# Attention bias loads split between two queues, and small TensorE products in another order

### What does this kernel compute?

```python
# layer 0: top-2 of 8 experts for each of the 4,096 rows
gates, idx = jax.lax.top_k(probs, TOPK)
hid = jax.nn.relu(jnp.einsum('nd,edf->nef', h_flat, exp_w1) + exp_b1)
eout = jnp.einsum('nef,efd->ned', hid, exp_w2) + exp_b2
y = jnp.einsum('ned,ne->nd', eout, combine)
...
# layer 2: 16 heads of 8 features, S = 32
scores = jnp.einsum('bhqd,bhkd->bhqk', q / math.sqrt(HEAD_DIM), k)
scores = scores + attention_bias                 # (128, 16, 32, 32)
scores = jnp.where(src_mask, -jnp.inf, scores.astype(jnp.float32))
probs = jax.nn.softmax(scores, axis=-1).astype(v.dtype)
ctx = jnp.einsum('bhqk,bhkd->bhqd', probs, v)
```

### What does the change do?

Only 16 tiles' bias is loaded early on SyncE. The other 16 tiles' bias is loaded from ScalarE's queue, one batch's 64 KB for each of 64 expert tiles, in two halves with a semaphore each; GpSimd masks each half when it has landed. In `context` the batch becomes the inner loop. In `scores` the batch becomes the inner loop too, and the head group turns with it, so that neighbouring products differ in both.

```diff
-    EARLY = NT - 8
+    EARLY = NT - 16
+    LATE = (NT - EARLY) // 2
...
-        def tile_pipeline(eng, step):
+        def tile_pipeline(eng, step, beside=None):
...
+            cut = 2 * LATE if beside else 0
+            for c in range(2 if beside else 0):
+                with eng.Fori(c * LATE, (c + 1) * LATE) as j:
+                    for q in range(4):
+                        step(Place(j, q), True, True, True, True)
+                        beside(j, q, c)
+            with eng.Fori(cut, (LIST - 3) // 4) as j:
...
-            with sp.Fori(0, NT - EARLY) as j:
-                for q in range(4):
-                    load(Place(j, q + 1), 4)
-                    store(Place(j, q - 2))
-                    load_bias(EARLY + j, q, ld_late)
-            with sp.Fori(NT - EARLY, (LIST - 7) // 4) as j:
+            with sp.Fori(0, (LIST - 7) // 4) as j:
                 for q in range(4):
                     load(Place(j, q + 1), 4)
                     store(Place(j, q - 2))
...
-            pool.wait_ge(ld_late, 16 * BT * (NT - EARLY))
-            with pool.Fori(0, NT - EARLY) as t:
-                masked(t + EARLY)
+            for c in range(2):
+                pool.wait_ge(ld_late[c], 16 * BT * LATE)
+                with pool.Fori(EARLY + c * LATE, EARLY + (c + 1) * LATE) as t:
+                    masked(t)
...
-            tile_pipeline(act, step)
+            def late_bias(j, q, c):
+
+                load_bias(act, EARLY + j, q, ld_late[c])
+
+            tile_pipeline(act, step, late_bias)
...
-                for b in range(BT):
-                    for j in range(HJ):
+                for r in range(HJ):
+                    for b in range(BT):
+                        j = (b + r) % HJ
                         lo = s * P + b * S
                         ins = pe.matmul(PS[S * b:S * b + S, j, 0:P], QT[32 * j:32 * j + 32, lo:lo + S],
...
-                for b in range(BT):
-                    for j in range(HJ):
+                for j in range(HJ):
+                    for b in range(BT):
                         ins = pe.matmul(bank(f"C{s}", g)[S * b:S * b + S, j * GV:(j + 1) * GV], PT[:, j, b * S:b * S + S], VB[:, s % 2, b, j, :],
```

More of the change, by code:

```diff
@@ L201, in build @@
         W = [ctx.enter_context(nc.psum_tensor(f"W{i}", [P, 512], F32)) for i in range(4)]
-        ld_first = sem("ld_first"); ld_angles = sem("ld_angles"); ld_rest = sem("ld_rest"); ld_exp_b = sem("ld_exp_b"); ld_x0 = sem("ld_x0"); ld_x = sem("ld_x"); ld_ids = sem("ld_ids"); ld_tab = sem("ld_tab"); ld_exp = sem("ld_exp"); ld_bias = sem("ld_bias"); ld_late = sem("ld_late"); ld_mask = sem("ld_mask")
+        ld_first = sem("ld_first"); ld_angles = sem("ld_angles"); ld_rest = sem("ld_rest"); ld_exp_b = sem("ld_exp_b"); ld_x0 = sem("ld_x0"); ld_x = sem("ld_x"); ld_ids = sem("ld_ids"); ld_tab = sem("ld_tab"); ld_exp = sem("ld_exp"); ld_bias = sem("ld_bias"); ld_late = [sem(f"ld_late{c}") for c in range(2)]; ld_mask = sem("ld_mask")
         st_wu = sem("st_wu"); ld_wsel = sem("ld_wsel"); out_done = [sem(f"out_done{i}") for i in range(2)]
@@ L295, in tile_pipeline @@
             step(Place(-1, 3), True, True, True, True)
-            with eng.Fori(0, (LIST - 3) // 4) as j:
+            cut = 2 * LATE if beside else 0
[5 more added lines that the diff above has]
+            with eng.Fori(cut, (LIST - 3) // 4) as j:
                 for q in range(4):
@@ L348, in build, with load_bias @@
         bias_view = a["fside_Bx16xSxS_0"].rearrange("b h q k -> b q h k")
+        def load_bias(eng, t, b, loaded):
+            eng.dma_start(BIAS[S * b:S * b + S, bass.ds(t, 1), :, :].rearrange("p o h k -> p (o h) k"),
+                          bias_view[bass.ds(t * BT + b, 1), :, :, :].rearrange("o q h k -> (o q) h k")).then_inc(loaded, 16)
         @block.sync
@@ L399, in _ @@
             sp.dma_start(maskb[:, :, :], a["mask_Bx1xSxS_bk0"].rearrange("(t b) o q k -> (b o q) t k", b=BT)).then_inc(ld_mask, 16)
-            def load_bias(t, b, loaded):
-                sp.dma_start(BIAS[S * b:S * b + S, bass.ds(t, 1), :, :].rearrange("p o h k -> p (o h) k"),
-                             bias_view[bass.ds(t * BT + b, 1), :, :, :].rearrange("o q h k -> (o q) h k")).then_inc(loaded, 16)
             with sp.Fori(0, EARLY) as t:
                 for b in range(BT):
-                    load_bias(t, b, ld_bias)
+                    load_bias(sp, t, b, ld_bias)
             sp.wait_ge(pads_ready, 1)
```

### Where does the old version spend its time?

How to read it: one execution, slowest core, us unless ns; L and a number is a source line. 1 busy time by engine, 2 the same in 40 slices (tenths; PEclk the granted TensorE clock), 3 DMA queues, 4 the chain that set the end, 5 groups by cost and what they waited for, 6 DMA issues and landing times.

```text
span 569.6 us, 17956 instructions
## 1 busy us (share of the span) xinstructions
PE 425.1 (75%) x5519; PEld 338.3 (59%) x5520; DVE 366.9 (64%) x1086; ACT 305.2 (54%) x536; POOL 325.6 (57%) x385
## 2 busy tenths in 40 slices
PE   2232233415999988999995069999999999999980
PEld 1121222315888787888885036668776767778750
DVE  3488888586444433444440478999889998766563
ACT  2533141302666555666662036676788888877660
POOL 7777667774778962400004888777768654332340
PEclk9999999999999999999996578999999999999996
DMA  4699777732454333221211111100001100000001
GB/s 122 137 297 169 148 150 144 145 103 61 121 135 114 78 79 78 66 72 55 60 44 41 41 38 36 31 22 25 26 17 31 35 12 21 21 4 20 13 27 37
DMA packets 119607, 40.92 MB, mean 72 GB/s; under 512 B 86734, under 2 KB 113730, under 8 KB 119554
## 3 DMA queue, kind: packets, MB, share of 16 engines
q1 hardware_dynamic: 112939, 29.09, 23.0%
q0 software_dynamic: 5232, 10.77, 6.2%
q10 hardware_dynamic: 1383, 0.34, 0.3%
HBM read 27.90 MB, written 12.27 MB: 71 GB/s over the span
## 4 chain that ended last, share of the span: by engine, by line
PE 61%; DVE 16%; issue 8%; SPq 5%; POOL 4%; ACT 2%; DMA 2%; DVEq 1%; POOLq 0%
PE W L1472 12%; PE PS L1481 10%; PE W L1542 5%; PE W L1583 5%; PE W L1592 5%; PE W L1561 4%; PE PS L1401 3%; PE W L1551 3%; PE W L1506 3%; PE PS L1531 2%; DVE xn L942 2%; PE PS L1465 2%; DMA X<-x_dram 2%; POOL ROOM L602 2%; PE W L1519 1%
## 5 line engine op out<-in xcount | busy, mean ns | idle before, releaser
L1472 PE MATMUL W<-EXP,hid 128*128 x568 | 81.5, 287 | 10.3 <-issue 6.3
L1159 DVE TENSOR_TENSOR hid<-PS,B1E 128x512 f32<-128x512 f32 x71 | 49.1, 692 | 60.4 <-PE PS L1481 44.9
L1472 PEld LDWEIGHTS W<-EXP,hid 128*128 128x128 f32 x568 | 69.5, 193 | 22.7 <-issue 21.9
L556 POOL DMA_INDIRECT expert_in_rows<-ROOM,pos_g x64 | 64.7, 1011 | 26.3 <-issue 19.2
L1481 PE MATMUL PS<-ROOM 128*128 128x128 f32 x568 | 77.7, 281 | 0.9 <-ACT ROOM L778 0.9
L782 ACT ACTIVATE hid<-hid 128x512 f32<-128x512 f32 x71 | 44.7, 630 | 54.8 <-DVE hid L1159 53.9
L1481 PEld LDWEIGHTS PS<-ROOM 128*128 128x128 f32 x568 | 71.5, 198 | 1.5 <-issue 1.5
L624 POOL TENSOR_TENSOR EXP<-EXP,mx 128x512 f32<-128x512 f32 x32 | 33.7, 1053 | 31.4 <-DVE mx L1234 31.1
L786 ACT ACTIVATE ROOM<-EXP 128x512 f32 x72 | 45.4, 630 | 11.3 <-DVE eight_at L1121 4.2
L583 POOL TENSOR_TENSOR BIAS<-BIAS,ot x32 | 39.4, 1271 | 15.7 <-DMA BIAS<-fside_Bx16xSxS_dram 15.7
L1167 DVE TENSOR_TENSOR ROOM<-W,B2E 128x128 f32<-128x128 f32 x71 | 20.7, 292 | 36.0 <-PE W L1472 22.5
(11 more groups left out here) (282 smaller groups left out, 985.4 us busy)
## 6 DMA issues: line engine op xcount, KB each, us to landing
BIAS<-fside_Bx16xSxS_dram SPq DMA_DIRECT2D x128, 64.0 KB
ROOM<-expert_in_rows SPq DMA_DIRECT2D x71, 64.0 KB
expert_out_rows<-ROOM SPq DMA_DIRECT2D x71, 64.0 KB
EXP<-L_cond_exp_w_dram SPq DMA_DIRECT2D x1, 2048.0 KB, 9.3
out_dram<-ot SPq DMA_DIRECT2D x8, 256.0 KB, 2.3
expert_in_rows<-ROOM,pos_g POOLq DMA_INDIRECT x64
w<-L_cond_W_dram SPq DMA_DIRECT2D x2, 256.0 KB
B2E<-L_cond_exp_b_dram SPq DMA_DIRECT2D x1, 512.0 KB, 9.4
```

The costliest lines, as they stand in the source:

```text
L556: pool.indirect_dma_start(out=hrows[:, :], out_offset=bass.IndirectOffsetOnAxis(ap=pos_g[:, c, k, t:t + 1], axis=0), in_=hrow[:, c, t, 0:D ...
L1159: dve.tensor_tensor(hid[:, 0, 2 + c, :].rearrange("p (c n) -> p c n", c=FC), PS[:, c, :].rearrange("p (c n) -> p c n", c=FC), bc(B1E[:, ba ...
L1472: ins = pe.matmul(W[2 + c][:, 0:P], hid[:, 0, 2 + c, k * P:(k + 1) * P], W2E[:, bass.ds(last_expert, 1), k, :].rearrange("p o d -> p (o d) ...
```

### What were the times without the change?

| what | us |
|---|---|
| median of 3 runs (570.36 to 572.68) | 572.57 |
| the profiled execution, its time | 571.4 |
| its span on the core | 569.6 |
| TensorE busy, whole span | 425.1 |
| TensorE busy, 395 to 450 us | 55.00 of 55.00 |
| VectorE busy, 395 to 450 us | 48.90 of 55.00 |
| ScalarE busy, 395 to 450 us | 42.92 of 55.00 |
| ScalarE idle ahead of the 71 relus (L782) | 54.8 |
| one late or early bias load's issue on SyncE (L403), median | 0.326 |

### What happened to the run time?

The edit saved 2.3% of the run time.

The changed kernel took 558.34 us (median of 4 runs, 558.05 to 559.85) against 571.79 us before (four runs as well, one more than in the table above); ratio 0.977, 95% interval 0.9748 to 0.9792. Its profiled execution has a span of 556.6 us against 569.6.

The account below looks back on a forecast made before the run. It took SyncE's queue to bound part of the expert stage and gapless TensorE to bound attention: 572.6 less 5 us for the bias move and 5 for context, about 562.5 us, range 553 to 570.

Parts of the forecast that it names:

- SyncE's queue sets the pace of part of the expert stage, worth 3 to 6 us: Expert stage, about 199 to 223 us: moving bias loads takes SyncE from 2.51 to about 2.1 us a tile; 5 us taken.
- ScalarE has room for the issue: Expert stage: ScalarE's 0.35 us bias issue in 64 tiles should fit its idle time, about 0.77 us a tile.
- The mask additions stay ahead of need: Expert stage: the mask additions come later, but still before the last tiles; no size given.
- The scores' diagonals bring nothing: Attention's scores calls, 0.43 us each: they seem at their floor already, so the diagonals were given nothing.
- Context comes half way to the scores' pace: Attention's context calls: 0.85 to 0.42 us saves 13 us over 32 calls, or nothing; half way, less VectorE's share, 5 us.
- TensorE is busy without a gap, so whatever its products lose comes off the time, for all 32 calls: Attention: TensorE has no gaps, so time saved in its products shortens the kernel; 13 us for 32 context calls at full pace.
- VectorE takes part of it back: Attention: VectorE, busy 48.90 of 55 us, takes back some of context's half-way gain, leaving 5 us.

### Why was the prediction right on the sign and the range, and which steps were off?

The forecast was 562.5 us, from 5 us in the expert stage and 5 us in attention; the kernel took 558.34. The main cause of the gain is the order of context's 16 small products, with the four batches, and so the four sets of 32 output partitions, in turn: a call fell from 0.85 to 0.40 us, and attention from 264.9 to 256.3 us. The second is the bias loads that left SyncE's queue; the expert stage ended 4.4 us earlier. With the bias move alone the kernel took 568.82 us, with only context's old order put back 567.01.

- **SyncE's queue sets the pace of part of the expert stage, worth 3 to 6 us.** Right, and 5 us was a little high. Over six profiled kernels with the moved loads the stage ended 3.1 to 5.0 us earlier (4.4 in the changed kernel); most of that spread arises in its first eight tiles. From the ninth tile to the last it took 142.86 us before and 139.3 to 139.6 us in all six, so the move is worth about 3.4 us. With one unused register read per tile put on SyncE's queue, and no transfer, it took 142.50 us, and attention's first gather started at 304.63 us (304.70 before the change). SyncE's queue had needed 2.51 us a tile against TensorE's 2.22 to 2.24, and the prefetched tiles hid that until 199 us.
- **ScalarE has room for the issue.** Right, at a small price. Its idle time ahead of the relus fell from 54.8 to 34.6 us and was not used up. An issue takes 0.337 us, in part beside the running copy of a weight: from that copy's start to the start of ScalarE's next copy it was 0.54 us before and 0.76 after (medians over 71 tiles). The tiles run at 2.252 us (28 tiles of the changed kernel) instead of 2.228 (24 tiles of the kernel before, once SyncE no longer held the chain); 0.024 us times 64 loads is an estimated 1.5 us that the move pays back. That the issue is the reason was read from the trace and not tried by itself.
- **The mask additions stay ahead of need.** Right: the last starts at 296.0 us and takes 1.27, and the first gather starts at 300.33.
- **The scores' diagonals bring nothing** (batch and head group turning together in the scores' products). Right: 0.43 us a call in both orders, and attention of 265.1 us with the diagonals and context's old order, against 265.0 us with the old order in both.
- **Context comes half way to the scores' pace.** This term was mis-sized. The full way to 0.43 us was priced at 13 us and then halved, because the trace of before could not say whether weight loads would hold the call at 0.85. They did not: 0.40 us, 14.4 us over 32 calls. The term was 5 us, and attention gave 8.6. Taking half was a choice between two cases, and neither the whole way nor nothing was ruled out by a row; that 8.6 of 14.4 us lies not far from half is luck, as the calls came the whole way and the missing part was lost for another reason, the next point. The values' calls, which already turned the column group with each product and streamed 128 columns in 1.01 us, were the row nearer to the outcome.
- **TensorE is busy without a gap, so whatever its products lose comes off the time, for all 32 calls.** This step failed at the start of attention. It was read from 395 to 450 us, and there it holds in the main: a round of four context calls got 1.40 us shorter of 1.80. But nine of the 32 calls stand between the first gather and the first of the second feed-forward products, and there the chain of the kernel before crossed VectorE from 357 to 372 us. That stretch went from 85.9 to 85.5 us, 0.4 of a possible 4.05. So 3.65 of the 5.8 us that the calls saved and attention did not show are missing there, and the rest in the rounds behind.
- **VectorE takes part of it back.** Right in kind, and not the largest part. With VectorE's expert sums and rotation cut to a few columns, the two orders of context differed by 10.7 us of attention instead of 8.8, so VectorE held about 2 us, most of them at the start: from the first gather to the first of the second feed-forward products 1.8 us of 4.05 then came through instead of 0.4. A round then gained 1.55 us of 1.8, with the chain passing over ScalarE's gelu. Of the 3.7 us that are still missing, 2.25 are lost ahead of that first product and about 1.45 behind it; which engine holds them was not tried.

The Trainium skill, on its page "TensorE: Matmul & The Clock Gate", section "Part 3: Packing small matmuls — row/col tiling", says that products whose outputs lie in different groups of 32 partitions run side by side, and gives 2.38 times for three groups at 512 columns. This case's trace agrees in kind: four groups at 36 columns made the call 2.1 times as fast (0.85 to 0.40 us), two groups 1.5 times (0.55 us).

### What carries over to other kernels?

Where many small products share a call, let the loop that picks the output partitions be the innermost, and look for a call in the same kernel that already does so: its time per call is a first estimate of what the order is worth. On a queue, add up the issue times per step, not its busy share: one that needs 2.51 us in a pipeline of 2.22 us hid behind its prefetch for many tiles here and then set the pace. When the engine without gaps is relieved, look where each of its relieved calls stands: those in a stretch whose chain runs over another engine give back little (0.4 of 4.05 us here). Price the rest at the pace of the next engines, and measure that by lightening one of them.

### What did the runs show of the hardware that was not expected?

A context call of 16 products (128 rows deep, 32 output partitions, 36 columns) took 0.85, 0.55 and 0.40 us with one, two and four column groups in turn, which fits 0.25 + 0.60/n: the gain goes on from two to four groups, but does not halve. The scores' 16 products of 32 rows and 128 columns took 0.43 us both when neighbours differed in the row group alone and when they differed in row and column group.
